# Distance stage: the second mean is subtracted on ScalarE instead of VectorE

### What does this kernel compute?

```python
def _ln_c(v, eps=1e-6):
    m = jnp.mean(v, axis=-1, keepdims=True)
    s = jnp.var(v, axis=-1, keepdims=True)
    return (v - m) / jnp.sqrt(s + eps)

def trend_attention(query, key, value):        # query = key = _ln_c(x)
    q = query - jnp.mean(query, axis=-1, keepdims=True)
    k = key - jnp.mean(key, axis=-1, keepdims=True)
    qk = jnp.einsum('bdnl,bdml->bdnm', q, k)
    q2 = jnp.sum(q * q, axis=-1)
    k2 = jnp.sum(k * k, axis=-1)
    score = -(q2[..., :, None] + k2[..., None, :] - 2.0 * qk)
    weight = score_to_weight(score)            # by the rank of each score in its map
    return jnp.einsum('bdnm,bdmh->bdnh', weight, value)
```

### What does the change do?

VectorE no longer subtracts the second mean from `q_tile`. It writes the negated mean (factor -0.5) and raises a new semaphore `q_mean`. ScalarE waits for it at the head of each round, ahead of that round's evictions, and adds the negated mean to each of the 8 maps with an Identity activation whose bias is the mean of the row; each one raises `q_ready`, and TensorE waits for all 8 before it transposes. Nothing else is changed.

```diff
--- before.py
+++ after.py
@@ -341,7 +341,7 @@
 
         @block.vector
         def _(dve):
-            per_round = (GROUP + 6) + (GROUP + 2) + (GROUP + 5) + 2 + GROUP
+            per_round = (GROUP + 6) + (GROUP + 2) + (GROUP + 5) + 2
             with dve.Fori(0, ROUNDS // 2) as i:
                 own = Steps(s["dist_dve"], (batch * ROUNDS + i * 2) * per_round)
                 for u in range(2):
@@ -366,12 +366,9 @@
                     row_moments(dve, own, q, GROUP, t, 0.0)
                     dve.wait_ge(s["dist_done"], g * GROUP + GROUP)
                     own.did(dve.tensor_scalar(c.q_norm[u][:, :], t.var_eps[:, :], float(L), None, ALU.mult))
-                    n = own.did(dve.tensor_scalar(t.mean[:, :], t.mean_sum[:, :], 0.5, None, ALU.mult))
+                    n = own.did(dve.tensor_scalar(t.mean[:, :], t.mean_sum[:, :], -0.5, None, ALU.mult))
                     dve.wait_ge(own.sem, own.at(n))
-                    for j in range(GROUP):
-                        n = own.did(dve.tensor_scalar(q[:, j, :], q[:, j, :], t.mean[:, j:j + 1], None, ALU.subtract))
-                    dve.wait_ge(own.sem, own.at(n))
-                    dve.sem_inc(s["q_ready"], 1)
+                    dve.sem_inc(s["q_mean"], 1)
                 assert own.n == 2 * per_round, own.n
 
         @block.tensor
@@ -379,7 +376,7 @@
             with pe.Fori(0, ROUNDS // 2) as i:
                 for u in range(2):
                     g = batch * ROUNDS + i * 2 + u
-                    pe.wait_ge(s["q_ready"], g + 1)
+                    pe.wait_ge(s["q_ready"], g * GROUP + GROUP)
                     for h in range(2):
                         for j in range(HALF):
                             last = pe.transpose(c.bank[h][:, j * N:(j + 1) * N], c.q_tile[u][:, HALF * h + j, :], c.ident[:, :])
@@ -399,6 +396,10 @@
             with act.Fori(0, ROUNDS // 2) as i:
                 for u in range(2):
                     g = batch * ROUNDS + i * 2 + u
+                    act.wait_ge(s["q_mean"], g + 1)
+                    for j in range(GROUP):
+                        act.activation(c.q_tile[u][:, j, :], c.q_tile[u][:, j, :], ACT.Identity,
+                                       bias=rows[u].mean[:, j:j + 1]).then_inc(s["q_ready"], 1)
                     for h in range(2):
                         act.wait_ge(s["transposed"], g * 2 + h + 5)
                         src = c.bank[h][:, :]
@@ -1422,7 +1423,7 @@
             c.inv_sum = [c.sb(f"inv_sum{u}", [P, HALF]) for u in range(2)]
             c.undone_at, c.swapped_at, c.unsort_steps = unsort_schedule()
             c.sort_at = sort_schedule()
-            dist = semaphores(c, "dist", x_free=0, x_in=2, var=0, power=0, dist_dve=0, transposed=0, q_ready=0,
+            dist = semaphores(c, "dist", x_free=0, x_in=2, var=0, power=0, dist_dve=0, transposed=0, q_mean=0, q_ready=0,
                               copied=0, gram=0, dist_done=0, dist_out=2)
             sort = semaphores(c, "sort", keys_in=2, band_closed=0, places_set=0, sort=0, unsort=0, passed=0,
                               places_found=0, ranks_out=0, kept=0, mask_stored=RING, mask_in=RING)
```

### What does the profiler show before the change?

How to read it: one execution, slowest core, us unless ns; L and a number is a source line. 1 busy time by engine, 2 the same in 40 slices (tenths; PEclk the granted TensorE clock), 3 DMA queues, 4 the chain that set the end, 5 groups by cost and what they waited for, 6 DMA issues and landing times. The chain is left out here.

```text
span 40627.5 us, 300056 instructions
## 1 busy us (share of the span) xinstructions
PE 20642.1 (51%) x75812; PEld 14891.9 (37%) x75812; DVE 25716.8 (63%) x35446; ACT 10489.7 (26%) x26331; POOL 1836.6 (5%) x1686
## 2 busy tenths in 40 slices
PE   1030301103030110304788888888888878888888
PEld 0020201102020110203666666643333347777776
DVE  8979798897979789797322222269999971111111
ACT  1221313222131322214322222223333352222222
POOL 0000000000000000001100000000000020000000
PEclk5565655556565555657555555579999985555555
DMA  2232423233242323324111111111111120000000
GB/s 95 102 95 92 105 81 105 90 102 95 92 105 83 103 90 102 95 92 120 46 27 27 27 27 27 27 33 35 37 35 37 35 84 19 19 19 19 19 19 18
DMA packets 1990881, 2516.87 MB, mean 62 GB/s; under 512 B 485328, under 2 KB 1405904, under 8 KB 1989584
## 3 DMA queue, kind: packets, MB, share of 16 engines
q1 hardware_dynamic: 1988112, 2514.45, 20.6%
q10 hardware_dynamic: 2496, 0.01, 0.0%
HBM read 1359.56 MB, written 1154.55 MB: 62 GB/s over the span
## 5 line engine op out<-in xcount | busy, mean ns | idle before, releaser
L1038 PE MATMUL psum<-scan_y,rnn_vt 128*128 128x16 f32 x32764 | 9354.8, 366 | 2247.4 <-ACT scan_y L1062 2247.4
L1038 PEld LDWEIGHTS psum<-scan_y,rnn_vt 128*128 128x128 f32 x32764 | 8181.2, 310 | 4180.6 <-ACT scan_y L1062 4180.6
L679 PE MATMUL psum<-rank_tile,ident 128*128 128x512 f32 x512 | 270.4, 611 | 15421.4 <-DMA x_tile<-in_x_dram 15421.4
L1062 ACT ACTIVATE scan_y<-psum 128x16 f32<-128x16 f32 x16384 | 2998.3, 183 | 11642.1 <-PE psum L1038 11642.1
L679 PEld LDWEIGHTS psum<-rank_tile,ident 128*128 128x128 f32 x512 | 79.3, 196 | 15422.8 <-issue 15422.8
L965 DVE TENSOR_TENSOR scan_out<-scan_x,psum 128x512 f32<-128x512 f32 x512 | 352.2, 688 | 8254.5 <-PE psum L1019 8254.5
L599 ACT ACTIVATE kept<-places 128x2048 int16<-128x2048 int16 (+11 forms) x1448 | 2461.5, 1711 | 3939.8 <-DVE places L564 3939.8
L561 DVE COPY_PREDICATED places<-mask,places 128x2048 int16<-128x2048 int16 (+11 forms) x1448 | 3070.8, 2162 | 346.5 <-ACT kept L599 285.7
L539 DVE TENSOR_TENSOR mask<-keys 128x2048 bf16<-128x2048 f32 (+11 forms) x1448 | 3040.7, 2100 | 210.3 <-DMA keys<-dist_band 206.4
L564 DVE COPY_PREDICATED places<-mask,kept 128x2048 int16<-128x2048 int16 (+11 forms) x1448 | 3034.6, 2147 | 0.3
L541 DVE TENSOR_TENSOR keys<-keys 128x2048 f32<-128x2048 f32 (+10 forms) x1432 | 3005.8, 2099 | 0.0
(11 more groups left out here) (179 smaller groups left out, 27430.5 us busy)
## 6 DMA issues: line engine op xcount, KB each, us to landing
swap_masks<-mask SPq DMA_DIRECT2D x304, 512.0 KB, 2.6
mask<-swap_masks SPq DMA_DIRECT2D x304, 512.0 KB, 3.4
scan_x<-x_mixed SPq DMA_DIRECT2D x512, 256.0 KB
rank_tile<-rank_band SPq DMA_DIRECT2D x256, 384.0 KB, 3.5
normed_tile<-normed SPq DMA_DIRECT2D x128, 640.0 KB, 6.3
swap_masks<-mask SPq DMA_DIRECT2D x152, 448.0 KB, 2.4
mask<-swap_masks SPq DMA_DIRECT2D x152, 448.0 KB, 3.2
x_tile<-in_x_dram SPq DMA_DIRECT2D x128, 512.0 KB, 3.8
```

Of the source, the lines that this page charges most:

```text
L1038: pe.matmul(c.bank[u][:, columns(k)], vt, y, start=False, stop=True, skip_group_check=True).then_inc(s["pre_ready"], 1)
L1062: act.activation(c.scan_y[u][:, e], c.bank[u][:, e], ACT.Sigmoid).then_inc(s["y_ready"], 1)
```

### What were the times without the change?

| | |
|---|---|
| median of 3 runs | 40663.92 us (40663.76 to 40666.85) |
| profiled execution | 40629.43 us, span 40627.5 us |
| VectorE busy | 25716.8 us (63%) |
| TensorE matmul busy | 20642.1 us (51%) |
| ScalarE busy | 10489.7 us (26%) |
| mean granted TensorE clock | 0.607 of full speed |

### What was predicted before the run?

ScalarE's queue, become a ring at TensorE's low clock, was taken as the bound: 2 x (10.5 + 2.4) + 1.3 = 27.1 us a pair, 6.7 more, 64 times: +426 us, 41,090; slightly reduced to 41,060 us, range 40,850 to 41,170.

### What happened to the run time?

Run time went up by 1.1%.

The changed kernel takes 41,099.93 us (median of 4, 41,089.49 to 41,107.91), the kernel before 40,665.38 us beside it: 434.6 us more, a ratio of 1.0107, 95% interval [1.0095, 1.0119].

What follows compares the result with a forecast made beforehand.

Steps and rivals of the forecast that it cites:

- VectorE sets the pace before, and is relieved: Distance stage: VectorE limits a pair of rounds at 20.44 us; without the subtractions its pair falls to about 16.7 us.
- the 0.2 us of waiting: VectorE's wait behind its eight subtractions, some 0.2 us a round, taken to vanish with their 1.66 us.
- the ring: ScalarE's queue: subtractions between one round's distance evictions and the next transposes end the overlap; 27.1 us a pair.
- The round's own length at the low clock: From a round's first transpose to its last eviction: 10.5 us at the low clock, 7.9 at full clock.
- Eight subtractions, priced from evictions out of PSUM: ScalarE, each round: priced by four distance evictions in 1.14 us, eight subtractions take 2.3 us, 2.4 with the handover.
- each round would start at half clock: TensorE: the new pauses between rounds, 3.7 us or 4.9 with the table load, make each round start at 1.2 GHz.
- the rule I read from one pause: TensorE's granted clock falls to half about 2.8 us after work stops, so a longer pause means a low start.
- The small discount: A little taken off the +426 us (41,090) for rounds that keep the clock, giving 41,060 us.
- The table load: ScalarE, head of each pair: the 1.28 us activation table load, hidden in idle time before, would be hidden no longer.

### Why was the prediction right, and where a step of it missed?

The forecast was 41,060 us in a range of 40,850 to 41,170, slower with a chance of 0.88; 41,100 us was measured.

**The main cause of the slowdown** is the place of the subtractions in ScalarE's queue. Behind one round's distance evictions and ahead of the next round's transposes, they close a ring, in which no round overlaps the next; a pair of rounds went from 20.44 us, set by VectorE, to 27.31 us, set by this ring, 64 times: 6.87 x 64 = 440 us for 434.6 measured. Three runs, in all of which ScalarE does the same subtractions, show the place to be the cause. With the table load taken out of the loop and the subtractions still in their place the kernel was 0.61% slower than before; with the subtractions moved ahead of the previous round's distance evictions (the table load is out of the loop there too) it was 0.19% slower, held by the load of x; and with the loads of x one pair earlier as well it was 0.43% faster, at 17.04 us a pair. That the earlier loads alone would have done nothing for the changed kernel was not run; its trace has VectorE's mean ready 10.5 us before ScalarE reads it.

**VectorE sets the pace before, and is relieved.** This step held: with the subtraction left out of both engines a pair took 17.13 us, 0.49% less time in all. The size was a little off, 16.7 us in the forecast. The eight subtractions were 1.66 us; the 0.2 us of waiting that I took off with them stayed, since the mean is waited for as before. The gain was there to be had and the ring hid it: in the changed kernel VectorE sits idle for 11 us of each pair.

**Pricing the ring.** For a pair 27.1 us were forecast and 27.31 measured. The round's own length at the low clock, read before as 10.5 us, was 10.34 and 10.79 us. Eight subtractions, priced from evictions out of PSUM at 2.3 us, took 2.44. The Trainium skill, "ScalarE: Activation LUTs", section "What ACT_TABLE_LOAD costs", gives an activation with a bias operand 280 ns + 0.833 ns an element, and 93 ns of overlap between neighbours. An estimate by that page is 387 ns for one of 128 elements and 2.44 us for eight; the trace agrees, with medians of 386 ns in the even rounds and 403 in the odd ones, and 2.44 us for eight.

**The clock.** That each round would start at half clock came true in 122 of 128 rounds: the transposes of both rounds of a pair took 1.97 us, where before the second round's took 1.04. This is also what makes the ring so dear. With constant matmuls in the pauses and nothing else changed, the clock's mean went from 0.70 to 0.98, five pairs of seven from 27.31 to 20.89 us and the loss from 1.07% to 0.23%. So in a pair that keeps the full clock the ring costs 0.45 us instead of 6.9; the whole run, in which some pairs still fell low, lost 94 us, 1.5 a pair. The two causes don't add up side by side: the ring makes the pauses and puts TensorE's pace on the path, and the low clock in it is most of what is then paid. The kernel before ran its first round of each pair at half clock too, but behind VectorE's pace: in that pair VectorE waited for its own results alone (0.7 us at the longest), so the low clock held up nothing there. The Trainium skill, "TensorE: Matmul & The Clock Gate", section "What's actually happening", says that "the default state is throttled, and activity releases the throttle". The run with the unused matmuls agrees with it.

**The step that missed** is the rule I read from one pause: that the clock had fallen some 2.8 us after the last matmul, so that a pause of 3.7 us means a low start. It gave the right answer for this kernel, but it isn't a rule. With the table load taken out of the loop all pauses were 3.5 us, and of the 120 rounds behind them 60 began at full clock and 60 at half, in turn. With 12 unused matmuls behind each round a pause of 2.3 us was left at the turn of the pair, and of the 56 rounds behind it 16 had their transposes at full clock and 15 wholly at half. In the changed kernel itself 6 of 64 rounds behind a pause of 3.5 us began at full clock. The length of one pause doesn't decide the clock; what decides it was not settled, so that the rule came out right here was in part luck. Nor does the clock at a round's start give its length: in a pair without the table load the round that began at full clock took 10.0 us and the one that began low 9.2, where the forecast had 7.9 and 10.5. The small discount that I took for rounds that might keep the clock, 30 of 426 us, is what separates the forecast from the measured time, together with the 0.2 us by which the pair was underpriced.

**The table load** of 1.28 us at the head of the pair, hidden before, came onto the ring as forecast. Its price was mis-sized: taken out of the loop alone it was worth 3.4 us a pair and 0.46% of the kernel, as the shorter pause also changed the clock. The Trainium skill, "ScalarE: Activation LUTs", section "What ACT_TABLE_LOAD costs", states 1283 ns for the load and some 1380 ns of drain for a switch to another set. The trace agrees on the 1.28 us. It shows no drain at this place: the load starts 0.02 us behind the last eviction and the next activation 1.29 us behind the load's start; whether the set changes here is not shown.

### What carries over to other kernels?

Work moved from a busy engine to an idle one is priced by where it stands in the receiver's queue: follow the chain once round, from the instruction that it now stands behind to the next round's first consumer, and compare the loop with the old pace. Here the kernel was 1.1% slower with the eight instructions of a round in one place, and 0.4% faster with them one place earlier, once the load of the input was also issued early enough and the table load was out of the loop. When such a ring opens pauses on TensorE, price its rounds at both clock levels, by rounds of the trace that ran at each.

### What did the runs show of the hardware?

- Twelve and eighteen unused matmuls a round, about 7 us of extra TensorE work in each pair, made the changed kernel 0.8% faster than without them; the mean granted clock of the first 159 us of distances went from 0.70 to 0.98.
- Taking a table load of 1.28 us out of a chain shortened it by 3.4 us, 1.4 where the load had stood and the rest in the rounds, at a mean clock of 0.76 instead of 0.70.
- Behind pauses of TensorE of one and the same length, 3.5 us, 60 rounds began at full clock and 60 at half; and the clock fell in the middle of a round whose last two pauses had been 0.98 and 1.31 us.
- An activation ahead of ScalarE's loop took the automatic table load out of the loop: 8 loads in 8 pairs of the first stage became 1. All the functions in that loop (Copy, Square, Identity) ran without a further load.
